# A hyperbolic attention and FP4 feed-forward layer: sums over partitions and channels folded by VectorE ahead of the products with ones, and k's row factor moved into the softmax exponentials

**Trace summary.** One profiled execution on the slowest core, in us unless ns is written; L12 is line 12 of the kernel. 1 busy time (PEld: TensorE's weight loads), 2 busy tenths in 40 slices (PEclk: granted clock), 3 DMA queues, 4 the chain that ended last, 5 costly groups with the idle time before them and its releaser, 6 DMA issues.

```text
span 3674.9 us, 30844 instructions; the slowest of 8 cores (3666.4 to 3674.9 us)
## 1 busy us (share of the span) xinstructions
PE 3634.6 (99%) x10624; PEld 1518.3 (41%) x10624; DVE 2236.0 (61%) x1783; ACT 858.7 (23%) x996; POOL 102.3 (3%) x184
## 2 busy tenths in 40 slices
PE   7999999999999999999999999999999999999998
PEld 4544444443333333333344444444444444444443
DVE  5678898976777877787765567740244202445800
ACT  2423334243455555555400000000000000000000
POOL 0000000000000000000000000000000000000000
PEclk8999999999999999999999999999999999999999
DMA  5223342433121212122033333232322232211331
GB/s 166 92 97 137 110 160 98 153 128 115 39 76 50 73 41 75 52 75 98 29 136 135 123 147 116 108 127 98 121 78 80 79 107 89 80 69 45 108 107 70
DMA packets 86024, 356.96 MB, mean 97 GB/s; under 512 B 8432, under 2 KB 24816, under 8 KB 59248
## 3 DMA queue, kind: packets, MB, share of 16 engines
q1 hardware_dynamic: 64048, 214.47, 17.5%
q0 software_dynamic: 21824, 140.52, 10.6%
HBM read 270.02 MB, written 84.93 MB: 97 GB/s over the span
## 4 chain that ended last, share of the span: by engine, by line
PE 91%; DVE 5%; issue 2%; ACT 1%; DMA 0%; DVEq 0%; SPq 0%; POOLq 0%; ACTq 0%
PE psB L614 16%; PE psA L600 16%; PE psA L602 16%; PE psB L558 13%; PE psA L542 9%; PE psA L498 7%; PE psA L504 5%; PE psB L542 4%; PE psB L570 1%; PE psB L475 1%; PE psB L464 1%; DVE q_s L792 1%; PE psB L454 1%; PE psB L456 1%; DVE q_x L819 1%
## 5 line engine op out<-in xcount | busy, mean ns | idle before, releaser
L600 PE MATMUL psA<-f_xq,f_wgu 128*128 128x512 f32 x1408 | 719.2, 592 | 0.0
L602 PE MATMUL psA<-f_xq,f_wgu 128*128 128x512 f32 x1408 | 719.0, 592 | 0.0
L614 PE MATMUL psB<-f_h,f_wd 128*128 128x512 f32 x1408 | 604.8, 592 | 1.9 <-DMA f_wd<-wd_q 1.9
L996 DVE TENSOR_TENSOR a_acc<-a_acc,a_e 128x2048 f32<-128x2048 f32 x192 | 439.1, 2287 | 85.9 <-ACT a_e L741 76.9
L558 PE MATMUL psB<-a_e,a_v 128*64 128x512 f32 x2048 | 476.9, 601 | 0.0
L741 ACT ACTIVATE a_e<-psA 128x1024 f32<-128x1024 f32 x342 | 333.5, 1022 | 518.2 <-PE psA L542 470.6
L498 PE MATMUL psA<-b_xn,b_z 128*128 128x512 f32 x1024 | 451.6, 600 | 0.0
L614 PEld LDWEIGHTS psB<-f_h,f_wd 128*128 128x128 f32 x1408 | 267.4, 190 | 338.9 <-issue 338.9
L600 PEld LDWEIGHTS psA<-f_xq,f_wgu 128*128 128x128 f32 x1408 | 267.4, 190 | 337.4 <-issue 337.4
L602 PEld LDWEIGHTS psA<-f_xq,f_wgu 128*128 128x128 f32 x1408 | 267.5, 190 | 336.7 <-issue 336.7
L750 ACT ACTIVATE f_sg<-psA 128x512 f32<-128x512 f32 x88 | 52.6, 598 | 1447.9 <-PE psA L602 1447.9
(11 more groups left out here) (106 smaller groups left out, 2528.8 us busy)
## 6 DMA issues: line engine op xcount, KB each, us to landing
f_wgu<-wgu_q SPq DMA_DIRECT2D x88, 1024.0 KB, 4.8
f_wd<-wd_q POOLq DMA_DIRECT2D x32, 1408.0 KB, 6.6
b_z<-z_t SPq DMA_DIRECT2D x64, 512.0 KB, 4.5
q_x<-wgu_b POOLq DMA_DIRECT2D x22, 1024.0 KB, 5.7
wgu_q<-q_x POOLq DMA_DIRECT2D x22, 1024.0 KB, 4.5
b_x<-x_p SPq DMA_DIRECT2D x16, 512.0 KB, 7.0
xq_sp<-q_x POOLq DMA_DIRECT2D x8, 1024.0 KB, 5.0
q_sp<-b_qk SPq DMA_DIRECT2D x16, 512.0 KB, 7.7
```

What stands on the lines that cost most here:

```text
L600: e.matmul(gate_ps[j % 2], w[:, kt * 256:kt * 256 + 128], xk, start=(kt == 0), stop=(kt == KT - 1))
L602: mm = e.matmul(up_ps[j % 2], w[:, kt * 256 + 128:kt * 256 + 256], xk, start=(kt == 0), stop=(kt == KT - 1))
L614: mm = e.matmul(dn_ps[t % 4], f_wd[t % 2][:, kt * 128:(kt + 1) * 128], f_h[c % 2][:, kt * C:(kt + 1) * C], start=(kt == 0), stop=(kt == IT ...
L996: e.tensor_tensor(a_acc[it % 2], a_acc[it % 2], grp, A.add).then_inc(s_acc, 1)
```

**Old kernel.**

- median of three runs: 3679.34 us
- profiled execution: 3676.41 us, its span 3674.9 us
- TensorE busy: 3634.6 us (99%)
- VectorE busy: 2236.0 us (61%)
- ScalarE busy: 858.7 us (23%)
- first stage, first projection product of each chunk: 45.4, 282.4, 476.2, 670.0 us
- first score product of attention: 854.6 us
- busy in 270 to 480 us: TensorE 208.7, VectorE 182.7, ScalarE 70.2 us
- busy in 960 to 1400 us (attention): TensorE 440.0, VectorE 355.4, ScalarE 223.4 us
- busy in 2050 to 2400 us (feed-forward): TensorE 350.0, VectorE 244.0, ScalarE 15.5 us
- VectorE, one quantisation unit of 256 columns, the sum of its operations' means: 18.0 us (four parts)
- granted clock, 60 to 270 us; 270 us to the end: 0.92; 0.99 to 1.00

**Reference program.**

```python
xn = _layernorm(x, axis=-1)
# Q and K, each:
lam = 2.0 / (1.0 - c * jnp.sum(x * x, axis=-1, keepdims=True))
z_norm = jnp.maximum(jnp.linalg.norm(z, axis=0), EPS)
two_cr = 2.0 * c_sqrt * r
inner = x @ (z / z_norm)
v = 2.0 * z_norm / c_sqrt * jnp.arcsinh(c_sqrt * lam * inner * jnp.cosh(two_cr) - (lam - 1.0) * jnp.sinh(two_cr))
w = jnp.sinh(c_sqrt * v) / c_sqrt
Q_or_K = w / (1.0 + jnp.sqrt(1.0 + c * jnp.sum(w * w, axis=-1, keepdims=True)))
V = x @ w_v.T + b_v
# 16 heads of 64
scores = jnp.einsum('bhqd,bhkd->bhqk', Qh, Kh) / np.sqrt(D_K)
out = jnp.einsum('bhqk,bhkd->bhqd', jax.nn.softmax(scores, axis=-1), Vh)
# feed-forward, also on xn, every operand rounded to FP4 in blocks of 16
h = jax.nn.silu(fp4_linear(xn, w_gate)) * fp4_linear(xn, w_up)
x = x + out + fp4_linear(h, w_down)
```

**Modification.** The products with ones no longer take eight or sixteen tiles each. VectorE first adds the tiles of x, of its squares, of the projected rows' squares and of the weights' squares, and one product (for the weights one per column tile) sums over the partitions. For k the product is turned round, so that its 512 sums lie on the partitions, and k's factor goes into the scale of the attention exponentials; k is stored as it comes. The pair's argument takes one VectorE step less before ScalarE's square and two in place of one after it. Reciprocals of q's factor and of the softmax sums become Ln and Exp on ScalarE. Fourteen quantisation units in place of twenty lie in the first stage, twelve in place of eight in attention.

```diff
-NU1 = 20
-NU2 = 28
+NU1 = 14
+NU2 = 26
...
-        for _ in range(3):
+        for _ in range(2):
...
+                    if p < 10:
+                        e.wait_ge(s_zsq, 2 * (p - 2) + 2)
...
+                if z == 0:
+                    e.wait_ge(s_sc, N_SC * tc + j + 1)
+                else:
+                    e.wait_ge(s_pv, N_PV * (8 * tc + b + 1))
...
-                e.wait_ge(s_sp[4], 16 * (NCH - 1))
-                e.dma_start(out=a_k[0][:, 0:S - C], in_=k_sp[0:128, 0:S - C]) \
-                    .then_inc(s_k0[0], 16)
+                e.wait_ge(s_sp[4], 16 * NCH)
+                e.dma_start(out=a_k[0], in_=k_sp[0:128, :]).then_inc(s_k0, 16)
...
-                    elif b == 7:
-                        store_qk(tc, 0)
-                    elif b == 8 and tc == NCH - 1:
-                        load_first()
+                    elif b in (6, 7):
+                        store_pair(tc, b - 2)
+                    elif b == 8:
+                        for j in range(4):
+                            store_pair(tc, j)
+                        store_pair(tc, 6)
+                    elif b == 9:
+                        store_pair(tc, 7)
+                        if tc == NCH - 1:
+                            load_first()
...
-            def stats(tc, k):
-                e.wait_ge(s_sqx, 4 * tc + k + 1)
-                if k == 0 and tc > 0:
-                    e.wait_ge(s_rows, N_ST * tc)
-                for kt in (2 * k, 2 * k + 1):
-                    e.matmul(sx_ps, ones, b_x[:, kt * C:(kt + 1) * C], start=(kt == 0),
-                             stop=(kt == KT - 1))
-                    mm = e.matmul(sq_ps, ones, b_sqx[:, (kt % 2) * C:(kt % 2 + 1) * C],
-                                  start=(kt == 0), stop=(kt == KT - 1))
-                mm.then_inc(s_st, 1)
+            def stats(tc):
+                e.wait_ge(s_xs, N_XS * (tc + 1))
+                e.matmul(sx_ps, ones, xs_x[:, 0:512], start=True, stop=True)
+                e.matmul(sq_ps, ones, xs_s[:, 0:512], start=True, stop=True).then_inc(s_st, 1)

             def norms(b):
-                e.wait_ge(s_zsq, 2 * b + 2)
+                e.wait_ge(s_zf, N_Z * (b + 1))
                 for i in range(2):
-                    for kt in range(KT):
-                        mm = e.matmul(norm_ps[:, 2 * b + i:2 * b + i + 1],
-                                      b_vst[i][:, kt * 128:(kt + 1) * 128], ones[:, 0:1],
-                                      start=(kt == 0), stop=(kt == KT - 1))
+                    mm = e.matmul(norm_ps[:, 2 * b + i:2 * b + i + 1], b_vst[i][:, 0:128],
+                                  ones[:, 0:1], start=True, stop=True)
                 mm.then_inc(s_nrmz, 1)

-            def squares(tc, b):
-                p = 8 * tc + b
-                e.wait_ge(s_pa, N_PA * (p + 1))
-                if b % 4 == 0 and p > 0:
-                    e.wait_ge(s_rd, 2 * (p // 4) - 1)
-                for i in range(2):
-                    mm = e.matmul(ss_ps, ones, p_f[:, i * 512:(i + 1) * 512],
-                                  start=(b % 4 == 0 and i == 0), stop=(b % 4 == 3 and i == 1))
-                mm.then_inc(s_ss, 1)
+
+
+            def squares(tc, z):
+                p = 2 * tc + z
+                e.wait_ge(s_f, N_F * (p + 1))
+                if z == 0:
+                    if tc > 0:
+                        e.wait_ge(s_rk, 4 * tc - 3)
+                    e.matmul(ss_ps, ones, p_g, start=True, stop=True).then_inc(s_ss, 1)
+                else:
+                    e.wait_ge(s_rd, 4 * tc + 1)
+                    for j in range(4):
+                        mm = e.matmul(ss_ps[:, j * 128:(j + 1) * 128],
+                                      p_g[:, j * 128:(j + 1) * 128], ones, start=True, stop=True)
+                    mm.then_inc(s_ss, 1)
...
-                        if tc == 0 and 1 <= b < 8:
-                            norms(b)
-                        if 2 <= b < 10:
-                            squares(tc, b - 2)
-                        if 3 <= b < 7 and tc + 1 < NCH:
-                            stats(tc + 1, b - 3)
+                        if b in (6, 10):
+                            squares(tc, (b - 6) // 4)
+                        if b == 7 and tc + 1 < NCH:
+                            stats(tc + 1)
+                if tc == 0 and 1 <= b < 8:
+                    norms(b)

             e.wait_ge(s_ones, 1)
-            for k in range(4):
-                stats(0, k)
+            stats(0)
...
-                    e.wait_ge(s_rd, 4 * NCH)
+                    e.wait_ge(s_rk, 4 * NCH)
...
-                    e.wait_ge(s_nrm, 3 * (it - 2) + 1)
+                    e.wait_ge(s_rc, 2 * (it - 2) + 1)
...
+                if k == 0 and tc > 0:
+                    e.wait_ge(s_xn, N_XN * tc)
+                elif k > 1:
+                    e.wait_ge(s_xs, N_XS * tc + 2 * k - 2)
+                e.activation(xs_s if k == 0 else b_sqx, b_x[:, k * 1024:(k + 1) * 1024],
+                             AF.Square).then_inc(s_sqx, 1)
...
-            def root(tc, z):
-                p = 2 * tc + z
-                e.wait_ge(s_ss, 4 * (p + 1))
-                if p > 0:
-                    e.wait_ge(s_sc, N_SC * p)
+
+            def root_q(tc):
+                e.wait_ge(s_ss, 2 * tc + 1)
+                if tc > 0:
+                    e.wait_ge(s_sc, N_SC * tc)
                 e.activation(r_d, ss_ps, AF.Ln, bias=4.0).then_inc(s_rd, 1)
-                e.wait_ge(s_rd, 2 * p + 1)
+                e.wait_ge(s_rd, 4 * tc + 1)
                 e.activation(r_d, r_d, AF.Exp, scale=0.5).then_inc(s_rd, 1)
+                e.wait_ge(s_rd, 4 * tc + 2)
+                e.activation(r_d, r_d, AF.Ln, bias=2.0).then_inc(s_rd, 1)
+                e.wait_ge(s_rd, 4 * tc + 3)
+                e.activation(r_d, r_d, AF.Exp, scale=-1.0).then_inc(s_rd, 1)
+
+            def root_k(tc):
+                rk = c_rk[:, 4 * tc:4 * tc + 4]
+                e.wait_ge(s_ss, 2 * tc + 2)
+                e.activation(rk.rearrange("p (j o) -> p j o", o=1),
+                             ss_ps.rearrange("p (j o) -> p j o", o=128)[:, :, 0:1], AF.Ln,
+                             bias=4.0).then_inc(s_rk, 1)
+                e.wait_ge(s_rk, 4 * tc + 1)
+                e.activation(rk, rk, AF.Exp, scale=0.5).then_inc(s_rk, 1)
+                e.wait_ge(s_rk, 4 * tc + 2)
+                e.activation(rk, rk, AF.Ln, bias=2.0).then_inc(s_rk, 1)
+                e.wait_ge(s_rk, 4 * tc + 3)
+                e.activation(rk, rk, AF.Exp, scale=-1.0, bias=LN8).then_inc(s_rk, 1)
...
-                e.wait_ge(s_pv, N_PV * p + 4)
-                if p > 0:
-                    e.wait_ge(s_pa, a0)
-                e.activation(p_c, p_b, AF.Square).then_inc(s_pa, 1)
-                e.wait_ge(s_pa, a0 + 1)
+                for i in range(2):
+                    cs, col = slice(i * 512, (i + 1) * 512), slice(2 * b + i, 2 * b + i + 1)
+                    e.wait_ge(s_pv, N_PV * p + i + 1)
+                    if p > 0:
+                        e.wait_ge(s_pa, a0)
+                    e.activation(p_c[:, cs], p_a[:, cs], AF.Square, scale=c_nc1[:, col],
+                                 bias=c_ns2r[:, col]).then_inc(s_pa, 1)
+                e.wait_ge(s_pa, a0 + 2)
                 e.activation(p_c, p_c, AF.Ln, bias=1.0).then_inc(s_pa, 1)
-                e.wait_ge(s_pa, a0 + 2)
+                e.wait_ge(s_pa, a0 + 3)
                 e.activation(p_c, p_c, AF.Exp, scale=0.5).then_inc(s_pa, 1)
...
                 a0 = N_PA * p
-                e.wait_ge(s_pv, N_PV * p + 5)
-                e.activation(p_c, p_c, AF.Ln).then_inc(s_pa, 1)
-                e.wait_ge(s_pa, a0 + 4)
+                for i in range(2):
+                    cs, col = slice(i * 512, (i + 1) * 512), slice(2 * b + i, 2 * b + i + 1)
+                    e.wait_ge(s_pv, N_PV * p + 3 + i)
+                    e.activation(p_c[:, cs], p_c[:, cs], AF.Ln, bias=c_ns2r[:, col]) \
+                        .then_inc(s_pa, 1)
                 if tc > 0:
                     e.wait_ge(s_sp[b], 16 * tc)
                 for i in range(2):
-                    cs = slice(i * 512, (i + 1) * 512)
-                    e.activation(b_qk[b][:, cs], p_c[:, cs], AF.Exp,
-                                 scale=c_t2[:, 2 * b + i:2 * b + i + 1]).then_inc(s_pa, 1)
+                    cs, col = slice(i * 512, (i + 1) * 512), slice(2 * b + i, 2 * b + i + 1)
+                    e.wait_ge(s_pa, a0 + 5 + i)
+                    e.activation(b_qk[b][:, cs], p_c[:, cs], AF.Exp, scale=c_t2[:, col]) \
+                        .then_inc(s_pa, 1)
                 for i in range(2):
-                    cs = slice(i * 512, (i + 1) * 512)
-                    e.activation(p_e[:, cs], p_c[:, cs], AF.Exp,
-                                 scale=c_nt2[:, 2 * b + i:2 * b + i + 1]).then_inc(s_pa, 1)
+                    cs, col = slice(i * 512, (i + 1) * 512), slice(2 * b + i, 2 * b + i + 1)
```

(229 more changed lines are left out.)

52 lines of the change are left out of this document (26 added, 26 removed).

**Outcome.** Run time went down by 2.8%.

The changed kernel takes 3574.78 us (median of four runs; the kernel before 3678.38 us beside it), a ratio of 0.972 with a 95% interval of 0.9704 to 0.9735. The forecast was 3564 us, 3546 to 3592.

What follows compares the result with a forecast made beforehand. TensorE, busy 3634.6 of 3674.9 us, was taken as the bound. Gains of 50 us up to the second chunk, 50 from the second and third and 18 from the fourth, together 118, less 3 for stalls, gave 3564 us, range 3546 to 3592.

Steps and rivals of the forecast that it cites:

- TensorE is the limit, VectorE is not, in the later chunks: Later projection chunks: VectorE needs about 14.5 us a pair, near TensorE's 13.8, and TensorE stays the bound.
- A later chunk becomes 168.5 us, the last gives 18: Second and third projection chunks fall from 193.8 to about 168.5 us, giving 50; the fourth, from 184.6, gives 18.
- The start gives 10 us: Before the first projection product: four rounds of square and product become adds, giving 10 of the first stretch's 50 us.
- VectorE becomes the limit in the first chunk, 16 to 20 us a pair: First chunk: VectorE's folds, sums, quantisation part and waits for ScalarE's constants take 16 to 20 us against TensorE's 14.4.
- The first projection products of the second chunk at 232 us, and that chunk 25 us shorter: Stretch up to the second chunk's first product shrinks from 282 to about 232 us; that chunk from 193.8 to 168.5.
- 3 us off for stalls in the later chunks: Later chunks: 3 us taken off the gain for stalls, as VectorE's time a pair comes near TensorE's.
- The strongest way to the other side: Rival: VectorE's chain through ScalarE paces every pair at over 17 us, later savings lost, about 3640 us; within 2%, 0.04.

**Why the forecast held, and where one of its steps missed.**

The main cause of the outcome, 3678.4 to 3574.8 us, is TensorE's own work. In the first stage it was idle for 6.5 us of 809 after its first projection product, and the change takes away 116 of the 128 products of 512 columns with ones (16 of 128 columns are new) and 112 of 128 one-column products. At 0.86 us for one of 512 columns, and 0.23 and 0.22 us for the small ones (16 in 3.63 us, 4 in 0.89), that is 121 us of TensorE's time at full clock. Its busy time fell by 112.6 us, as the first two chunks then ran at a lower clock, and its idle time rose by 10.9; the span fell by 101.7 us. With 70 such products put back, a trace at a granted clock of 0.81 was longer than that of a kernel without them, at the same clock, by 22.0 us for 21 products and by 7.4 for 7: each costs its full 1.05 us there, 0.86 at full clock, and nothing of it is hidden. VectorE's relief was not the gain: with the quantisation units alone moved away from the first stage, cores at equal mean clocks of 0.982 took 3701.0 us against 3700.5 us.

- **TensorE is the limit, VectorE is not, in the later chunks.** Right. With only the quantisation units moved in the kernel before, VectorE did 26.7 us less in the second chunk and the chunk took 195.0 us, at a clock of 0.99, against 193.8 at 1.00.
- **A later chunk becomes 168.5 us, the last gives 18.** Right: the third took 168.3 us, the fourth fell from 184.6 to 166.6. Of the 18 us of the fourth, 4.0 are a wait of TensorE for projected squares that went, and 14 are products.
- **The start gives 10 us.** Right, 45.4 to 35.4 us: the rounds of square and product that waited for each other are replaced by adds.
- **VectorE becomes the limit in the first chunk, 16 to 20 us a pair.** Right in kind: a round measured 18.2 us against TensorE's 14.2. It showed as three waits of TensorE behind VectorE's folds, the adds of the weights' squares, 9.5 us together. With the fold ahead of the other sums and 7 quantisation parts there in place of 11, these waits went; by the clock of each (179.2 us at 0.97, 206.1 at 0.87) the chunk fell from 179 to 174 us of full-clock time.
- **The first projection products of the second chunk at 232 us, and that chunk 25 us shorter.** This step missed: 241.5 us, and 15.3. The forecast took every product after the start at 0.86 us. From 141 to 291 us the granted clock was 0.81, and a product took 1.05 us. Of the 150 us, 19% is 28 us, 19 in the first chunk and 9 in the second. The forecast allowed 26 us over the bare products of the first chunk (232 - 35 - 171) and nothing in the second; lost were 35 us (9.5 of waits, 19 in this stretch, some 5 at a low clock in the chunk's first microseconds and behind the first wait) and 10.

  What the stretch costs the whole is less than 28 us: cores that ran the same program without it were 21 us faster, 3550 to 3553 us in place of 3571 to 3573. A likely reason, not shown, is that a pair at 0.81 takes TensorE 14.2 / 0.81 = 17.5 us, near the 18.2 us of VectorE's round, so that at full clock part of the time would come back as waits. The forecast lies between the two, some 12 us above a kernel without the stretch and 11 below the measured one.

  The Trainium skill, "TensorE: Matmul & The Clock Gate", section "Seeing it yourself", states a peak-current limit of 13/16 of the clock (0.81) once three cores of a die run dense matmuls, held while the load lasts. The level agrees. That it lasts with the load does not, since the clock was 1.00 again from about 300 us at the same density, and the kernel before ran its dense second chunk at 1.00 on all eight cores.
- **3 us off for stalls in the later chunks.** Not needed: TensorE waited for nothing there. The wait of 1.9 us for a weight tile in the feed-forward part went too.
- **The strongest way to the other side,** VectorE's chain pacing every pair at over 17 us, held for the first chunk alone, where the folds and the weights' constants are.

What brought the clock down at 141 us is open. That TensorE's waits did it was my theory, and it fails. With the folds ahead and fewer parts, so without those waits, two cores still ran at 0.81 from 40 to 185 us with no idle time at all, while two others of the same execution ran at 0.98. And eight cores of the changed kernel itself, waits and all, had no such stretch. The kernel without the waits was not seen at full clock, so what it would save is open too.

**What to carry to other kernels.**

Where TensorE runs without a break, price a change by the products it takes out, one by one, and expect that sum; relief of an engine that nobody waits for is worth nothing by itself. Then look for the one stretch in which the work handed over makes the other engine slower per step than TensorE, and put first in its order what TensorE waits for. Keep a term for the clock in stretches that become denser: here a stretch of 150 us at 0.81 cost 21 us beside a gain of 104, by the cores that ran without it.

**What the runs showed of the hardware.**

A granted clock of 0.81, neither 1.2 nor 2.4 GHz, held for 150 us on all eight cores in one execution of the changed kernel, with TensorE 99% busy in it, and went away at the same density. In two other executions half of the cores did without it.

It came to cores by pairs. With the folds ahead and fewer parts, cores 4 and 5 had 0.81 from 40 to 185 us and cores 6 and 7 had 0.98, in one execution and on the same die. In one execution of the changed kernel cores 4 and 5 took 3550.3 and 3551.0 us, cores 6 and 7 3571.2 and 3571.1 us.

An exponential of 128x1024 took 1022 ns with a constant scale and 1110 ns once the scale was a per-partition column (rows of before, then of after):

```profile
L741 ACT ACTIVATE a_e<-psA 128x1024 f32<-128x1024 f32 x342 | 333.5, 1022 | 518.2 <-PE psA L542 470.6
```

```profile
L783 ACT ACTIVATE a_e<-psA,b_sm 128x1024 f32<-128x1024 f32 x342 | 365.1, 1110 | 423.0 <-PE psA L550 414.0
```

The Trainium skill, "ScalarE: Activation LUTs", section "What ACT_TABLE_LOAD costs", gives about 93 ns for each such pointer operand; the 88 ns here agree (79 ns, 1035 to 1114, for those that read the other PSUM tile). ScalarE had 423 us of idle time ahead of these exponentials and TensorE never waited for them, so it cost nothing.
